# A decoder layer with attention, context attention and a mixture of experts: GpSimd's context keys placed ahead of its subtractions, ScalarE's router exponentials ahead of the mixed heads' move

## What was changed

In a round with a sequence b, GpSimd computes the context keys of sequence b + 1 ahead of its two subtractions and ahead of the last pair of row writes of sequence b - 1. Before, it did so behind them. ScalarE does the router's exponentials of sequence b ahead of the move of the mixed heads of sequence a. Before, it did so behind it. TensorE's and VectorE's lists are the same as before.

```diff
--- before.py
+++ after.py
@@ -635,6 +635,7 @@
                         into_slots(b - 1, idx_slot, row, (1,), (2, 3))
                         need(pool, "s2_exp", a, 4)
                         into_slots(b - 1, idx_slot, row, (1,), (4, 5))
+                    context_keys(b + 1)
                 if a is None:
                     pool.wait_ge(S["consts"], 16)
                     pool.wait_ge(S["xv_ev"], B)
@@ -653,7 +654,6 @@
                     need(pool, "mid", c)
                     nc.gpsimd.tensor_tensor(parts[:, :, 2], rest[:], parts[:, :, 1], ALU.subtract).then_inc(S["low"], 1)
                 if b is not None:
-                    context_keys(b + 1)
                     norm_scale(b, 2)
 
             def norm_scale_of(b, t):
@@ -861,11 +861,11 @@
                 if c is not None and a is None:
                     need(act, "low", c)
                     copy_part(act, 2)
+                if b is not None:
+                    router_exp()
                 if a is not None:
                     need(act, "mixed_mm", a)
                     nc.scalar.activation(mixed_f[:].rearrange("p c t -> p (c t)"), SB[:, 0:512], ACT.Copy).then_inc(S["mixed_ev"], 1)
-                if b is not None:
-                    router_exp()
                 if a is not None and c is not None:
                     values()
                 if b is not None:
```

## What the kernel has to compute

```python
# x (4, 256, 256), context (4, 64, 256)
x = layernorm(x + self_attention(x))      # 16 heads of 16; g * linear memory + (1 - g) * softmax attention
x = layernorm(x + context_attention(x))   # rmsnorm, q from x, k and v from the context, mask, sigmoid gate
x = layernorm(x + moe(x))

# moe: 64 experts, 8 for each token, 64 places for each expert
probs = softmax(x @ gate_w.T)
w, sel = top_k(probs, 8)
w = w / sum(w)
pos = place of each token in the order of its expert      # kept if pos < 64
h = silu(inp @ wg[e]) * (inp @ wu[e])
y[tok] += (h @ wd[e]) * w
```

## The kernel as it stood

| | before |
|---|---|
| median of 3 runs | 323.83 us (323.0 to 327.95) |
| profiled execution | 323.63 us, span 321.7 us |
| granted TensorE clock, mean | 0.992 |
| PE busy | 282.9 us (88%) |
| DVE busy | 232.3 us (72%) |
| ACT busy | 152.2 us (47%) |
| POOL busy | 150.5 us (47%) |
| chain that ended last | PE 47%, DVE 20%, issue 12%, ACT 8%, POOL 5%, DMA 5% |

### Profiler output for the unedited kernel

One profiled execution on the slowest core, in us unless ns is written; L12 is line 12 of the kernel. 1 busy time (PEld: TensorE's weight loads), 2 busy tenths in 40 slices (PEclk: granted clock), 3 DMA queues, 4 the chain that ended last, 5 costly groups with the idle time before them and its releaser, 6 DMA issues.

```text
span 321.7 us, 6037 instructions
## 1 busy us (share of the span) xinstructions
PE 282.9 (88%) x2044; PEld 190.2 (59%) x2044; DVE 232.3 (72%) x546; ACT 152.2 (47%) x276; POOL 150.5 (47%) x160
## 2 busy tenths in 40 slices
PE   8687898899888999789987988677899999979994
PEld 4474554676557667457744655543666666635882
DVE  0849656399966898966898176866888888775375
ACT  1820485226965237944259642620135556862034
POOL 2003023320144573771764626787778877884000
PEclk9999999999999999999999999999999999998998
DMA  7789907299997531271882529996959998667993
GB/s 240 275 210 352 303 4 195 67 291 273 373 385 226 143 124 63 85 215 49 259 335 78 152 64 286 333 324 171 267 156 204 158 160 149 70 75 128 374 365 104
DMA packets 46127, 65.01 MB, mean 202 GB/s; under 512 B 5871, under 2 KB 32236, under 8 KB 46098
## 3 DMA queue, kind: packets, MB, share of 16 engines
q1 hardware_dynamic: 38272, 55.16, 55.3%
q0 software_dynamic: 7104, 8.93, 14.3%
q10 hardware_dynamic: 722, 0.53, 0.6%
HBM read 35.75 MB, written 27.84 MB: 198 GB/s over the span
## 4 chain that ended last, share of the span: by engine, by line
PE 47%; DVE 20%; issue 12%; ACT 8%; POOL 5%; DMA 5%; SPq 2%; POOLq 0%; DVEq 0%; ACTq 0%
PE M L1514 14%; PE O L1514 14%; PE SB L1514 8%; DVE nmax L1066 8%; PE SA L1514 5%; POOL xin_d L594 3%; DMA acc_d<-xp_t,idx_out 3%; ACT probs L725 2%; DMA middle<-router 2%; PE O L2039 2%; SPq L413 1%; ACT early L725 1%; DVE xp L1059 1%; POOL acc_d L689 1%; DVE xmax L1057 1%
## 5 line engine op out<-in xcount | busy, mean ns | idle before, releaser
L594 POOL DMA_INDIRECT xin_d<-row,idx_slot x48 | 47.5, 990 | 26.4 <-issue 12.6
L689 POOL DMA_INDIRECT acc_d<-xp_t,idx_out x28 | 43.3, 1547 | 10.1 <-issue 6.1
L1514 PE MATMUL M<-middle 128*128 128x256 f32 (+3 forms) x144 | 27.1, 369 | 4.7 <-DMA middle<-router 1.4
L1514 PEld LDWEIGHTS M<-middle 128*128 128x128 f32 (+1 forms) x144 | 19.4, 189 | 12.0 <-issue 6.0
L1514 PE MATMUL M<-ones_sq 128*128 128x512 bf16 x89 | 24.9, 404 | 1.4 <-POOL mhalf L546 1.4
L648 POOL TENSOR_TENSOR early<-early 128x1024 f32<-128x1024 f32 x3 | 6.4, 2145 | 38.1 <-ACT early L735 38.1
L1514 PE MATMUL SA<-early 96*128 96x256 bf16 (+1 forms) x128 | 19.4, 274 | 3.2 <-DVE nmax L1066 1.8
L1514 PE MATMUL SB<-early 96*128 96x256 bf16 (+1 forms) x128 | 19.3, 273 | 2.5 <-DVE middle L1012 0.6
L1066 DVE TENSOR_REDUCE nmax<-SB 128x4 f32<-128x1024 f32 x16 | 19.5, 1218 | 2.5 <-PE SB L1514 2.5
L1066 DVE TENSOR_REDUCE nmax<-SA 128x4 f32<-128x1024 f32 x16 | 19.4, 1215 | 2.3 <-PE SA L1514 2.3
L1514 PE MATMUL O<-middle,early 128*128 128x256 f32 (+1 forms) x96 | 19.9, 353 | 0.6 <-DVE middle L1106 0.6
(11 more groups left out here) (308 smaller groups left out, 689.4 us busy)
## 6 DMA issues: line engine op xcount, KB each, us to landing
acc_d<-zeros SPq DMA_DIRECT2D x3, 2048.0 KB, 17.3
early<-early SPq DMA_DIRECT2D x46, 128.0 KB
xin_d<-zeros SPq DMA_DIRECT2D x1, 5136.0 KB, 18.3
early<-acc_d SPq DMA_DIRECT2D x20, 256.0 KB, 5.9
early<-wgu SPq DMA_DIRECT2D x12, 384.0 KB, 4.2
middle<-wgu SPq DMA_DIRECT2D x12, 384.0 KB, 9.1
gu_sb<-wgu SPq DMA_DIRECT2D x8, 384.0 KB, 7.4
early<-wd SPq DMA_DIRECT2D x12, 192.0 KB, 3.0
```

The costliest lines, as they stand in the source:

```text
L594: nc.gpsimd.indirect_dma_start(xin_d, bass.IndirectOffsetOnAxis(ap=idx[:, t, k:k + 1], axis=0), rows[:, t, 0:ROW], None, bounds_check=SLOT ...
L689: nc.gpsimd.indirect_dma_start(acc_d[p % CHAINS], bass.IndirectOffsetOnAxis(ap=idx_out[:, p:p + 1], axis=0), yw[:, p % YRING, :], None, bo ...
L1514: return nc.tensor.matmul(o, l, r, start=start, stop=stop)
```

## Expected

No single engine was taken to bound the kernel where the change acts. Terms +2.0 - 0.3 + 0 gave +1.7 us at most likely, less a little for absorbing waits: +1.4 us, so 325.2 us, range 322.7 to 327.0 us.

## Measured

The kernel now needs 0.82% more time.

| | before | after |
|---|---|---|
| median | 324.96 us (323.0 to 330.09, 15 runs) | 327.72 us (326.46 to 329.18, 15 runs) |
| profiled execution | 323.63 us, span 321.7 us | 326.89 us, span 324.7 us |
| PE, DVE busy | 282.9, 232.3 us | 284.6, 233.0 us |
| ACT, POOL busy | 152.2, 150.5 us | 152.0, 150.2 us |

The ratio is 1.0082 with a 95% interval of 1.0061 to 1.0103: the change costs 2.7 us (0.0082 x 324.96). The two spans differ by 3.0 us. With 15 runs the median of before is 324.96 us, 1.1 us above that of the three runs that the prediction started from.

The account below looks back on a forecast made before the run.

Parts of the forecast that it names:

- The step that failed: Second mixed round: L1132 slips in between the two key products, about 1 us earlier; the subtraction then runs over VectorE's features.
- the +2.0 us of the sum: Second mixed round: the later subtraction delays VectorE up to its context output, so TensorE's L1514 product starts some 2 us later.
- The forecast course: Second mixed round: L1132 gets in early, then GpSimd's first subtraction runs over the features (1.21 us) and VectorE's following work.
- the forecast 2 us: Second mixed round: TensorE's L1514 product, at 138.87 before, was to start some 2 us later.
- the forecast 2.0 to 2.5 us: Second mixed round: GpSimd, busy without a gap until 133.42, starts its first subtraction 2.0 to 2.5 us later.
- the forecast 0.3 us: VectorE's L1149, 1.34 us behind a key product, should take half; about 0.3 us of that on the path is given back.
- ScalarE's swap: Exponentials some 0.5 us earlier, mixed heads' move up to 0.6 us later; last round's output product 0.6 us later; sum 0.
- The deduction for waits that absorb something: From the second mixed round to the kernel's end: waits absorb a little of the +1.7 us, leaving +1.4 us.

## Afterwards

### Why the prediction was wrong

**The main cause.** In the second mixed round GpSimd has no idle time where the context keys now stand. Its two key products and its first subtraction follow one another without a gap, and VectorE's spreading of the weight sums (L1132), which took 0.43 to 0.51 us where it was not held, is shut out until all three are over: 5.05 us against 3.08 us before. TensorE waits 2.72 us for it instead of 0.75 us. With the keys left behind in this one round and the rest of the change kept, the kernel took 325.54 us beside 325.49 us of before (ratio 0.9991), and with short gaps between GpSimd's operations L1132 fell to 1.98 us.

**The time.** 325.2 us with a range of 322.7 to 327.0 us was forecast and 327.72 us was measured. The sign was right, slower within 2%. The loss was sized at 1.4 us and is 2.7 us. Another 1.1 us of the miss is the starting point, which 15 runs put at 324.96 us instead of 323.83 us. From 323.83 us the measured loss leads to 326.6 us, within the stated range, so the starting point is what carried the time out of it; the mechanism was off all the same.

**The step that failed.** The prediction said that L1132 would slip in between the two key products, about 1 us earlier, and that the subtraction would then hold VectorE's features of the next sequence (L1098) and what follows, for some 2 us. L1132 did not slip in, and ended 2.08 us later (137.95 against 135.87), while the features ran unhindered in 1.21 us. The first delay had the forecast size all the same, +2.09 us at L1098, since by either course VectorE goes on when GpSimd's subtraction ends, 2.08 us later than before. So the +2.0 us of the sum came true by another wait than the one it was reasoned from. The forecast course did happen where the keys were made to wait for L1132: the features took 3.18 us there and the round +1.31 us. The reading under this step was inexact too: the prediction took the 0.51 us of L1132 in the third mixed round (174.47) for a time with GpSimd idle, but GpSimd issued a row write from 173.75 to 174.72. A row write beside L1132 did not hold it; a GpSimd operation ready behind the row write did, even where it began 0.64 us later than L1132.

**The term that was missing.** Nothing in the sum stood for TensorE's clock. Behind the wait of 2.72 us its granted clock was 0.52 from 139.4 to 142.9, so it ran at 1.2 GHz, and eight products took 2.77 us instead of 1.99 us. Where VectorE takes these products over (L1145), the delay had grown from 2.09 to 3.22 us. With ten spare products in the wait the clock stayed at 1.00 and the round cost 1.64 us instead of 2.77 us, so the term is 1.13 us in the profiles; the medians do not resolve it (ratios of 1.0072 with the spare products and 1.0082 without). With the spare products the eight products started 2.05 us later than before (140.92 against 138.87), near the forecast 2 us, and without them 2.46 us later (141.33). The sum of the round is then +2.0 (L1132, 2.09 less the 0.10 that was there already) + 1.1 (clock) - 0.65 + 0.3 (the context residual, in the next paragraph) = +2.8 us, as measured.

**What held.** The context keys and the first subtraction do keep L1132 out, and the subtraction started 2.0 us later, the low end of the forecast 2.0 to 2.5 us (135.53 against 133.42, less the 0.10 us). VectorE's residual of the context block (L1149), which the key products had held, took 0.69 us instead of 1.34 us, and the 0.65 us came down to about 0.35 us on the path (the delay went from 3.22 to 2.57 and back to 2.87 us), as the forecast 0.3 us. In the first mixed round GpSimd still idled 9.24 us ahead of its subtraction, and the keys cost nothing there. ScalarE's swap was put at 0: alone it measured 1.0007. In the third round of that run TensorE's output product started 0.59 us later (191.14 against 190.55), as forecast, and the routing began 0.47 us earlier; the statistics, which before had stood behind the routing, started 0.15 us earlier, and the round was 0.20 us shorter. The deduction for waits that absorb something was wrong: the 2.67 us that were left at the third round's end were still 2.69 us at VectorE's first one-hot comparison of the last stage (L1433, 223.09 against 220.40).

**The port pair.** The Trainium skill, "SBUF — State Buffer", section "SBUF: two separate sides", calls the port pair that VectorE and GpSimd share an exclusive lock: of a GpSimd operation and a VectorE operation in a mode that uses both ports, or with two SBUF inputs, the one that starts first has it for its whole instruction while the other is blocked. The traces agree on the blocking (0.43 us where it was not held, 5.05 us in the changed kernel). They differ in two points: L1132 was blocked although its row starts 0.64 us ahead of the first key product, and it stayed blocked for three instructions of GpSimd and not for one, until a gap was put between them. The Trainium skill, "SBUF — State Buffer", section "Who interferes with whom", says that a VectorE instruction with two SBUF inputs contends with a GpSimd instruction that reads SBUF. By that rule L1098 must wait behind the subtraction, and the trace of the kernel whose keys waited agrees, with 3.18 us against 1.21 us.

### What to carry to other kernels

Idle time of an engine is not free room for its work if another engine shares something with it: look at what VectorE does in SBUF while GpSimd would run, and at how long a run of GpSimd operations without a gap becomes, since an operation of half a microsecond was held to the end of the run here, although it started ahead of it. Check a move in every round of a pipelined loop and not in the typical one: the same line cost nothing in two mixed rounds and 2.8 us in the one between them, where GpSimd had no slack. When a change makes TensorE wait some microseconds, read the granted clock behind the wait too, as the slower products added 1.13 us to 1.64 us here.

### What the runs showed of the hardware that was not expected

- VectorE's one-input operation L1132 did not get in at the boundaries between GpSimd's operations that stood queued one behind the other (5.05, 5.05 and 5.07 us in three kernels), but did when GpSimd waited for each of its own key products (1.98 us). Nor did its earlier start help: it was held from 0.64 us ahead of the first of these operations, beside a row write of GpSimd, and took 0.43 us beside such a row write when GpSimd had nothing ready behind it. The two-input L1149 had got in between two key products in the kernel before: it ended at 142.97 while the products ran from 141.38 to 143.87. What decides between the two cases is open: they differ in the kind of VectorE's operation, and no run exchanged that alone.
- A row write of GpSimd took 0.97 us to issue in most places. Begun while a VectorE operation with two SBUF inputs was open, it took 1.81 us (behind L1098, with the keys made to wait) and 1.50 us (behind L1120, with the gaps). Both times it ended 0.89 us after VectorE's operation did (145.04 against 144.15, 141.03 against 140.14).
- A wait of TensorE of about the same length lowered its clock in some kernels and not in others. It fell behind the waits of 2.72 and 2.73 us for L1132, to 0.52, and stayed at 1.00 behind waits of 3.06 and 2.70 us for the context output, where the eight products took 1.99 and 2.00 us. Why is open.
- One profile lost 5 us in the first 24 us, at a granted clock of 0.82, where the edited code had not been reached. For a change of this size the distance between two fixed points of the trace says more than one span.
